# Attention times values as 32-row strips in four banks, in a fused transformer block

**Profiler page.** How to read it: one execution, slowest core, us unless ns; L and a number is a source line. 1 busy time by engine, 2 the same in 40 slices (tenths; PEclk the granted TensorE clock), 3 DMA queues, 4 the chain that set the end, 5 groups by cost and what they waited for, 6 DMA issues and landing times.

```text
span 102.3 us, 1969 instructions; the slowest of 8 cores (98.3 to 102.3 us)
## 1 busy us (share of the span) xinstructions
PE 88.8 (87%) x797; PEld 63.5 (62%) x797; DVE 52.4 (51%) x142; ACT 33.6 (33%) x83; POOL 10.2 (10%) x29
## 2 busy tenths in 40 slices
PE   6949949999999396999996899999999799978950
PEld 2449427979847134968954894996773598524330
DVE  0222263742496055324997529707737750485961
ACT  5210064742650495123411042141202587125000
POOL 7700060000000050800000000000002000000000
PEclk9999999999999999999999999999999999999999
DMA  2689999989999999999999999200000000000001
GB/s 70 137 188 296 324 308 322 306 208 234 299 336 329 297 327 352 348 330 348 312 375 308 319 335 391 90 0 0 0 0 0 0 6 0 0 0 0 0 0 51
DMA packets 3288, 19.29 MB, mean 189 GB/s; under 512 B 336, under 2 KB 1360, under 8 KB 2000
## 3 DMA queue, kind: packets, MB, share of 16 engines
q1 hardware_dynamic: 3280, 19.17, 59.3%
HBM read 19.04 MB, written 0.13 MB: 187 GB/s over the span
## 4 chain that ended last, share of the span: by engine, by line
DMA 44%; PE 29%; DVE 10%; SPq 10%; issue 2%; ACT 2%; DVEq 0%
DMA w_qkv_g<-in_w_qkv 44%; PE ps L283 16%; SPq L236 10%; PE ps L490 6%; PE ps L534 3%; PE ps L478 2%; DVE w_emb L915 1%; DVE hmax L970 1%; PE ps L558 1%; PE ps L468 1%; DVE w_qkv L981 1%; DVE w_qkv L961 1%; DVE w_qkv L966 1%; ACT w_emb L680 1%; DVE xmod L812 0%
## 5 line engine op out<-in xcount | busy, mean ns | idle before, releaser
L289 PE MATMUL ps<-warm 128*128 128x512 bf16 x57 | 15.5, 410 | 1.0 <-POOL warm L245 1.0
L283 PE MATMUL ps<-xmT,w_qkv_g 128*128 128x128 f32 x128 | 15.2, 277 | 1.2 <-DMA w_qkv_g<-in_w_qkv 1.1
L283 PEld LDWEIGHTS ps<-xmT,w_qkv_g 128*128 128x128 f32 x128 | 14.7, 192 | 2.2 <-DMA w_qkv_g<-in_w_qkv 1.5
L289 PEld LDWEIGHTS ps<-warm 128*128 128x128 bf16 x57 | 5.8, 103 | 7.0 <-issue 1.3
L490 PE MATMUL ps<-w_out,aT 128*128 128x256 f32 x32 | 7.8, 388 | 0.2 <-DVE aT L866 0.2
L646 ACT ACTIVATE kh<-ps,pack 128x128 f32<-128x128 f32 x16 | 4.6, 371 | 10.2 <-PE ps L283 10.2
L283 PE MATMUL ps<-w_qkv,pack 128*128 128x256 f32 x24 | 6.4, 396 | 1.4 <-DMA w_qkv<-in_w_qkv 1.4
L283 PE MATMUL ps<-w_qkv_g,xmT 128*128 128x512 f32 x16 | 7.6, 599 | 0.0
L828 DVE TENSOR_TENSOR qh<-ps,pack 128x512 f32<-128x512 f32 x4 | 2.8, 690 | 8.1 <-issue 5.2
L490 PEld LDWEIGHTS ps<-w_out,aT 128*128 128x128 f32 x32 | 5.8, 190 | 1.5 <-issue 0.8
L283 PE MATMUL ps<-ada_w,cond_rep 128*128 128x512 f32 (+1 forms) x16 | 6.1, 505 | 0.0
(11 more groups left out here) (161 smaller groups left out, 133.1 us busy)
## 6 DMA issues: line engine op xcount, KB each, us to landing
w_qkv_g<-in_w_qkv SPq DMA_DIRECT2D x4, 1536.0 KB, 40.4
w_out<-in_w_out SPq DMA_DIRECT2D x1, 2048.0 KB, 41.3
w_ff<-in_w_ff SPq DMA_DIRECT2D x2, 1024.0 KB, 37.1
w_qkv<-in_w_qkv SPq DMA_DIRECT2D x2, 768.0 KB, 9.6
ada_w<-in_ada_w SPq DMA_DIRECT2D x1, 1536.0 KB, 15.8
wgu<-in_w_gate_up SPq DMA_DIRECT2D x1, 1408.0 KB, 24.5
rows<-in_rows SPq DMA_DIRECT2D x1, 1280.0 KB, 20.7
wdn<-in_w_down SPq DMA_DIRECT2D x1, 768.0 KB, 27.1
```

The lines of the kernel that those rows point to most:

```text
L283: last = mm(dst, w, m, start=(k == 0), stop=(k == len(pairs) - 1))
L289: mm(ps[:, b, :], warm[:, :], warm[:, :].unsqueeze(1).broadcast_to([P, 4, P]), start=True, stop=True)
```

**Timings so far.**

| | before |
|---|---|
| time, median of 2 runs | 105.15 us (105.05 to 105.25) |
| the profiled execution's own time | 104.05 us |
| its span, slowest core (all cores) | 102.3 us (98.3 to 102.3) |
| TensorE matmul, busy | 88.8 us (87%) |
| TensorE weight load, busy | 63.5 us (62%) |
| VectorE / ScalarE / GpSimd, busy | 52.4 / 33.6 / 10.2 us |
| granted TensorE clock, slowest core | 0.998 |
| chain that ended last | DMA 44%, PE 29%, DVE 10%, SyncE queue 10% |

**Reference program.**

```python
x1 = _ln(x) * (1.0 + scale1) + shift1
qkv = (x1 @ qkv_w + qkv_b).reshape(Bc, Tc, 3, H, DH)      # H = 16, DH = 128
q, k, v = (qkv[:, :, 0], qkv[:, :, 1], qkv[:, :, 2])
attn = jnp.einsum('bthd,bshd->bhts', q, k) * scale
attn = jax.nn.softmax(attn, axis=-1)
attn_out = jnp.einsum('bhts,bshd->bthd', attn, v).reshape(Bc, Tc, INNER)
attn_out = attn_out @ out_w + out_b
x = x + gate1 * attn_out
```

**Change tried.** Probabilities are transposed by one instruction a group into a packed tile. Attention times values becomes one matmul per head and sequence, with 32 rows of `vh` as weights and 32 columns of `hpT` moving, and each sequence has a bank (4 to 7). Keys and queries have one bank each (0 and 1); the scores share bank 0 with the keys, values have bank 2, the output sum bank 3. The projection of a group now waits until the scores of the group before it are shifted. The last group is no longer handed over in halves. A GpSimd memset of `hpT` goes.

```diff
-        hsc, hpr, hpT = sb("hsc", [P, HG, T]), sb("hpr", [P, HG, T]), sb("hpT", [P, HG, N])
+        hsc, hpr, hpT = sb("hsc", [P, HG, T]), sb("hpr", [P, HG, T]), sb("hpT", [P, HG, T])
...
-        kh_ps, qh_ps = [bank(0), bank(2)], [bank(1), bank(3)]
-        vh_ps, hsc_ps, aT_ps, y3_ps = bank(5), bank(6, cols=P), bank(7), bank(4, cols=D)
+        kh_ps, qh_ps, vh_ps, y3_ps = bank(0), bank(1), bank(2), bank(3, cols=D)
+        hsc_ps = bank(0, cols=HG * T)
+        aT_ps = ps[:, 4:8, 0:HG * T]
...
-            G.memset(hpT[:, :, :], 0.0).then_inc(sem("zeros_set"), 1)
...
-                if g >= 2:
-                    pe.wait_ge(sem("kh_kept"), g - 1)
-                    pe.wait_ge(sem("qh_kept"), g - 1)
-                elif g == 1:
-                    pe.wait_ge(sem("mod_kept"), NA)
-                project(g, 1, kh_ps[g % 2], "kh_made")
-                project(g, 0, qh_ps[g % 2], "qh_made")
+                if g:
+                    pe.wait_ge(sem("hshifted"), g)
+                    pe.wait_ge(sem("qh_kept"), g)
+                project(g, 1, kh_ps, "kh_made")
+                project(g, 0, qh_ps, "qh_made")
...
                 for h in range(HG):
-                    last = mm(aT_by(g, h), vh[g % 2][:, h * DH:(h + 1) * DH], hpT[:, h, :], start=True, stop=True)
-                    if g == NG - 1 and h == HG // 2 - 1:
-                        last.then_inc(sem("aT_made"), 1)
+                    for b in range(B):
+                        seq = slice(b * T, (b + 1) * T)
+                        last = mm(aT_ps[:, b, h * T:(h + 1) * T], vh[g % 2][seq, h * DH:(h + 1) * DH], hpT[seq, h, :],
+                                  start=True, stop=True)
                 last.then_inc(sem("aT_made"), 1)
...
-                for b in range(B):
-                    seq = slice(b * T, (b + 1) * T)
-                    last = V.transpose(hpT[seq, :, seq], hpr[seq, :, :])
-                last.then_inc(sem("hpT_made"), 1)
+                V.transpose(hpT[:, :, :].rearrange("p h t -> p (h t)"), hpr[:, :, :].rearrange("p h t -> p (h t)")
+                            ).then_inc(sem("hpT_made"), 1)
...
                 parts = 2 if g == NG - 1 else 1
+                dve.wait_ge(sem("aT_made"), g + 1)
                 for j in range(parts):
-                    dve.wait_ge(sem("aT_made"), g + 1 + j)
...
-                    V.tensor_tensor(aT[g % 2][:, hs, :], ps[:, 0 if j else 7, j * n * N:(j + 1) * n * N].rearrange("p (h n) -> p h n", n=N),
-                                    qkv_b[:, first:first + n].unsqueeze(2).broadcast_to([P, n, N]), ALU.add
+                    V.tensor_tensor(aT[g % 2][:, hs, :].rearrange("p h (b t) -> p h b t", t=T),
+                                    aT_ps.rearrange("p b (h t) -> p h b t", t=T)[:, hs],
+                                    qkv_b[:, first:first + n].unsqueeze(2).unsqueeze(3).broadcast_to([P, n, B, T]), ALU.add
```

More of the change, by code:

```diff
@@ L183, in build @@
         xmT_ps = {1: bank(4, cols=D), 2: bank(5, cols=D)}
-        kh_ps, qh_ps = [bank(0), bank(2)], [bank(1), bank(3)]
-        vh_ps, hsc_ps, aT_ps, y3_ps = bank(5), bank(6, cols=P), bank(7), bank(4, cols=D)
+        kh_ps, qh_ps, vh_ps, y3_ps = bank(0), bank(1), bank(2), bank(3, cols=D)
+        hsc_ps = bank(0, cols=HG * T)
+        aT_ps = ps[:, 4:8, 0:HG * T]
         wsum_ps = bank(6, cols=2)
-        def aT_by(g, h):
-            return ps[:, 0 if g == NG - 1 and h >= HG // 2 else 7, h * N:(h + 1) * N]
         HF_BANKS = (0, 1, 2, 3, 6, 7)
@@ L453, in project_v @@
                 else:
-                    pe.wait_ge(sem("mod_kept"), 2)
+                    pe.wait_ge(sem("mod_kept"), NA)
                 accumulate(vh_ps, [(xmT[:, k, :], w_qkv[g][:, k, 2, :]) for k in range(KD)]).then_inc(sem("vh_made"), 1)
@@ L548, in _ @@
             keep_warm(16, 7)
-            pe.wait_ge(sem("zeros_set"), 2)
+            pe.wait_ge(sem("zeros_set"), 1)
             for j in range(2):
@@ L645, in keep_k @@
                     n = H + g * HG + h
-                    last = f(kh[g % 2][:, h, :], kh_ps[g % 2][:, h * N:(h + 1) * N], ACT.Identity, bias=qkv_b[:, n:n + 1])
+                    last = f(kh[g % 2][:, h, :], kh_ps[:, h * N:(h + 1) * N], ACT.Identity, bias=qkv_b[:, n:n + 1])
                 last.then_inc(sem("kh_kept"), 1)
@@ L827, in keep_q @@
                     dve.wait_ge(sem("hscores"), g - 1)
-                V.tensor_tensor(qh[g % 2][:, :, :], qh_ps[g % 2].rearrange("p (h n) -> p h n", n=N),
+                V.tensor_tensor(qh[g % 2][:, :, :], qh_ps.rearrange("p (h n) -> p h n", n=N),
                                 qkv_b[:, g * HG:(g + 1) * HG].unsqueeze(2).broadcast_to([P, HG, N]), ALU.add
@@ L852, in soft_heads @@
                     dve.wait_ge(sem("aT_made"), g)
-                else:
-                    dve.wait_ge(sem("zeros_set"), 1)
-                for b in range(B):
-                    seq = slice(b * T, (b + 1) * T)
-                    last = V.transpose(hpT[seq, :, seq], hpr[seq, :, :])
-                last.then_inc(sem("hpT_made"), 1)
+                V.transpose(hpT[:, :, :].rearrange("p h t -> p (h t)"), hpr[:, :, :].rearrange("p h t -> p (h t)")
+                            ).then_inc(sem("hpT_made"), 1)
             def keep_a(g):
```

**Predicted.** TensorE was taken to set the end from 56.62 us on, the weights' arrival before that. 105.15 us plus 0.45 for the hand-over and some 0.2 for slower attention gave 105.8 us, range 104.8 to 107.3.

**Effect.** New time over old: 1.0156, so slower.

| | before | changed |
|---|---|---|
| time, median | 104.63 us (10 runs) | 106.61 us (11 runs) |
| ratio to before | | 1.0156 (95%: 1.0102 to 1.0210) |
| profiled execution's own time | 104.05 us | 106.99 us |
| its span, slowest core (all cores) | 102.3 us (98.3 to 102.3) | 105.2 us (100.4 to 105.2) |
| TensorE matmul / VectorE, busy | 88.8 / 52.4 us | 92.4 / 48.6 us |

The kernel became 1.6% slower, 1.6 us (1.1 to 2.2). The kernel before was measured again beside the experiments (median 103.58 us beside the first four kernels, 103.88 beside the other two), and each ratio there is against that.

The account below looks back on a forecast made before the run.

Parts of the forecast that it names:

- hand-over term: Last group: first copy waits for all of attention times values, 0.9 instead of 0.46 us; 0.45 us on the path.
- The wait for the shifted scores: Projection of group 1 starts at 47.48 instead of 46.71 us; 0.8 us fit into 1.15 us idle time, costing nothing.
- Slower attention times values: 32 passes a group instead of 8: eight rounds take 0.89 to 1.1 us, up to 0.2 us lost a group.
- the strips run side by side: Attention times values: four strips load and run together, as small tiles overlap in the 32-row scores, 64 passes in 1.01 us.
- loads one after another: Strips' weight loads in sequence: 3.5 us a group, about 113 us in all; slower by over 2% had chance 0.13.
- The transposes off the path: Last group: transposes end at 73.58 us, TensorE is busy until 73.94; the packed one's 0.9 us saving doesn't shorten the path.
- Groups 2 and 3 hide the wait behind the output projection: For these groups the output projection lies between the scores and the next projection, and covers the wait.

Follow-up runs that it names:

- the first four kernels: Changed kernel with scores apart (1.0112), last group as before (1.0104), or strips undone (1.0079); and kernel before with the wait added, first try, no ratio.
- the other two: Kernel before with the wait for shifted scores added, second try (1.0090); changed kernel with scores apart and last group as before (1.0079).

**Why the prediction came near, and which of its terms were too small.**

The forecast was 105.8 us, 0.65 us over a base of 105.15: within 2%, and slower rather than faster. The kernel came out at 106.61 us against a base that had meanwhile settled at 104.63: 1.6 us slower (ratio 1.0156, 1.0102 to 1.0210). The direction and the hand-over term held, but two terms of the sum were far too small, and the loss was two and a half times the forecast one. That 106.61 still lay inside 104.8 to 107.3 us is owed to the width of the range, and that it lay no further off is in part luck, as the base came out 0.5 us lower.

The main cause of the slowdown is that three pieces of work or waiting were put on TensorE's own path, while the saving, the packed transpose, lies off it. The pieces are a wait of 0.87 us before the second projection of keys and queries (group 1), about 0.9 us over the four groups for attention times values in strips (matmuls with 32 rows of weights, four side by side), and 0.44 us for handing the last group over in one piece instead of halves. They add up to 2.2 us by TensorE's timeline, the top of the measured interval.

The two profiled executions show where the other 0.5 us went. From the first projection of keys and queries to the feed-forward, the cores that end late took 39.49 us in the mean before and 41.14 after (without the one core at the lower clock): 1.65 us more. The quickest core grew from 38.63 to 40.79, by the whole 2.16 us. So the late cores of the kernel before lost 0.86 us over their quickest, mostly idle time for the weights of group 2, and those of the changed kernel 0.35: the new losses took the place of some 0.5 us of idle time. The idle time differs from execution to execution, and this is one of each.

- **The wait for the shifted scores, priced at nothing: wrong.** With keys, queries and scores sharing banks, the second projection stands idle for 0.80 us and starts 0.87 us later. The prediction let 1.15 us of idle time for group 2's weights take that up. That number was read on one core. On the other three cores that ran to the end as late (101.9 to 102.2 us of span, against 102.3), the same idle time was 0.72, 0.28 and 0.27 us in the same trace. With this wait alone added to the kernel before, the time rose by 0.9% (0.5 to 1.4%), so more than half of the 0.87 us showed. In the trace of that kernel the late cores lost only 0.3 us against the one trace of the kernel before, so how much of the wait is absorbed stays open.
- **Slower attention times values, priced at 0.2 us: wrong in size.** That the strips run side by side was right: 32 passes take 1.02 us against 0.89 for the 8 whole-array ones, far from the 3.5 us that loads one after another would take. But the prediction counted only the passage, and in its sum only for one group, though it held three groups to be on the path. Each passage also pays 0.09 us to start the strips behind the projection and, in groups 0 and 1, 0.10 us in the whole-array matmuls that follow. Where all the strips were undone, 0.87 us came back on TensorE, and the ratio fell from 1.0156 to 1.0079 (1.0041 to 1.0118); with strips in three groups as the main loss left, it was 1.0079 too (1.0042 to 1.0116).
- **The hand-over of the last group in one piece, priced at 0.45 us: right.** With whole-array matmuls in both, the stretch from the last attention to the last output projection is 1.66 us in one piece and 1.22 us in halves, so 0.44 us.
- **The transposes off the path: right, by a thinner margin than it had.** Four took 1.25 us, one packed takes 0.31. The prediction gave them 0.36 us to spare, up to the attention's start; but in the kernel before the attention's weight loads start 0.08 us behind the transposes. With four of them put back in the last group, the hand-over in halves took 1.29 us instead of 1.22, so what the saving is worth there is at most that 0.07 us.
- **Groups 2 and 3 hide the wait behind the output projection: right.** On the changed kernel's slowest core the scores of group 2 are shifted at 66.41 us, and the next projection starts behind the output projection at 67.48 with no idle time.
- **The clock is not the cause.** The slowest core of the changed kernel's profile ran its first projection in 5.47 us instead of 3.84. In its rows the granted clock is at 0.50, that is 1.2 GHz, from 42 to 45 us, after TensorE had been busy half of the time from 38 to 40 us; a core of the kernel before was busy as little there (1.00 of 2 us, core 7) and kept the full clock. The other seven cores of the changed kernel show no such stretch there, and still have the 0.87 and 1.0 us of loss.

The Trainium skill, in "TensorEngine Tiling (Array Packing)", section "Tiling Modes", says that tiles execute weight loads and matmuls in parallel, and that changing the mode drains TensorE. The traces agree with the first: 32 passes take 1.02 us, though their 32 loads take 186 ns each. They agree with the second in direction: 0.09 us on the way into the strips and 0.10 us behind them, though no run shows that a drain is what fills them.

**What to carry to other kernels.**

Before idle time is counted as room for a new wait, read it on every core that ends late, not on the one that the page shows: here it was 1.15 us on that one and 0.27 to 0.72 us on three others. When small tiles replace a whole-array matmul of the same output, price the way in and out beside the passage, for every group that is on the path. Here the strips had nothing to gain: their weight loads kept TensorE's weight-load side busy for as long as the whole-array ones did (3.9 us over four groups in both kernels). A packed instruction on an engine that isn't waited for can be four times as fast and bring nothing, while the bank layout that came with it here took away double buffering and a hand-over in halves.

**What the runs showed of the hardware.**

A weight load of 32 rows by 128 columns is hardly shorter than one of 128 by 128. The groups of these loads in the changed kernel and in the kernel before (between the bars: busy us, mean ns of one):

```profile
L473 PEld LDWEIGHTS ps<-hpT,vh 32*128 32x128 f32 x128 | 3.9, 186 | 0.7 <-issue 0.3
```

```profile
L478 PEld LDWEIGHTS ps<-hpT,vh 128*128 128x128 f32 x32 | 3.9, 192 | 0.1
```

So eight rounds of strips a group, each strip with a quarter of the rows, keep the loads busy as long as eight full loads do. The Trainium skill, in "TensorE: Matmul & The Clock Gate", section "LDWEIGHTS (loading the stationary operand)", says that a load of 32 rows by 128 columns takes as long as one of 128 by 128; the two means agree with it.

Whole-array matmuls behind tiled work take longer even with no strips in the kernel. In the chain of the kernel before, the projection of values took 1.72 us behind whole-array attention and 1.91 us behind the tiled scores of the last group, and the output projection 1.73 us behind the projection of values and 1.92 us behind tiled scores. Behind the strips the projection of values takes 1.91 us too.
